# A graph layer and a routed feed-forward on one core: preparation of a batch in another order over its eight steps, and three PSUM banks in place of two for gathered pairs

## The chip, the cores and the metric

The kernel runs on one core of a Trainium2 chip. The metric is the device time of one execution in microseconds (us). The engines are named as in the profile: PE (TensorE matmul), PEld (its weight loads), DVE (VectorE), ACT (ScalarE), POOL (GpSimd), SP (SyncE, which here only issues transfers). PSUM is the memory that matmuls write; it has eight banks, here `ps[:, 0..7, :]`.

## The reference

The input is x, 12500 rows of 256, and 200000 edges (src, dst, weight), sorted by dst.

```
def _L0_gnn_ref(x, W, edge_row, edge_col, edge_val):
    support = jnp.matmul(x, W)
    msgs = support[edge_col] * edge_val[:, None]
    return jax.ops.segment_sum(msgs, edge_row, num_segments=N_NODES)

x = x + _L0_gnn_ref(_layernorm(x, axis=-1), L0_gnn_W, src, dst, edge_weight)
x = x + _L0_ffn_ref(_layernorm(x, axis=-1)[None], gate_w, gate_b, w1, b1, w2, b2)[0]
```

The call of the graph layer has src as edge_row and dst as edge_col: rows are gathered by dst, which is sorted, and summed by src. The second layer sends each row to one of eight experts. Everything is float32.

## The kernel before, in words

The work goes through four stages, one after the other.

**The front** (about 80 to 465 us). Edges lie in 112 chunks of 14 tiles of 128. Each chunk is sorted into buckets by the high part of src (98 blocks). Chunks are taken eight at a time, a half of a sweep (HALF = 8 steps, numbered k = 0 to 7; 14 halves). In each step the kernel does the main work of its own chunk: DVE multiplies the chunk's one-hots by the bucket starts (L945), writes a "ridge" (L950) and reduces the chunk before (L919); PE does the starts of the next chunk (L1579, L1580), the ridge matmuls (L1631) and the sum over one-hots (L1639). Beside it, steps 0 to 6 each do one block of x times W: PE multiplies the block before (L1596, `x_times_w`) and transposes the next one (L1588, `x_transpose`), ACT copies the transposes (L1392), evicts the product (L1355, L1356) and normalizes the next block (L1345), and POOL takes a difference (L673). There is one bank for the transposes and one for the product, so `x_times_w` of a block waits for the eviction of the block before.

Spread over the same eight steps is the preparation of the next half. On DVE: eight one-hots (L858, `one_hot`), seven statistics (L967) and what follows from them (L971, L973), the row counts (L880 to L885, `count_rows`), the table of bucket offsets (L891 to L899, `place_buckets`), the copy of the table of steps (L903, `take_step`) and the scale of the normalization (L815, L817). On PE: eight prefix sums of 14 matmuls (L1548, `prefix`), the totals (L1556), the offsets (L1561) and the steps (L1566). On ACT: the eviction of each prefix sum (L1330, `take_prefix`) and of the totals (L1334). Each engine's queue is in the order in which the Python code emits it, written out by hand in `sort_chunks` (one for DVE, one for PE) and `support` (ACT). Before, steps 0 to 3 have two one-hots and two prefix sums each; step 4 has the totals and four statistics; step 5 the row counts and three statistics; step 6 the offsets and `place_buckets`; step 7 the table of steps and the scale. Each engine waits on counters of the others (a semaphore and a count).

**The gather** (465 to 1182 us). 112 chunks again. For each chunk DVE builds selectors (L1023 to L1033), PE permutes the fields with them (L1658), DVE copies the result (L1044 to L1048), PE spreads the gather index over a tile (L1669), DVE compares it with the row number into a one-hot (L1066, four of 128 x 512), PE multiplies that one-hot by a window of 128 rows of the product (L1680, 32 matmuls of 256 columns, in eight pairs of one PSUM bank each), ACT evicts each pair (L1418), and POOL sends the message rows out to DRAM with four indirect transfers (L692). SP loads the windows (L529, a ring of four). A row buffer of messages is used again after four chunks, when its transfers have landed: `fields` on DVE waits for `g_sent`. PE's order in a chunk is permute of the next chunk, gather of quarters 0, 1 and 2, spread for the next chunk, gather of quarter 3. Before, pair p uses bank 5 + p % 2, and may start once the pair two before it is evicted.

**The bucket sums** (1186 to 2030 us) and **the routed layer** (to the end) are not touched.

Of the kernel before, what the change touches and what calls it, by code (L numbers as in the profile page):

```python
# [5 lines left out]
def bass_gnn_then_top1_ffn(  # L6
# [27 lines left out]
    N, D = x.shape  # L34
# [76 lines left out]
    with ctx:  # L111
# [294 lines left out]
        s_out = [sem(f"s_out{i}") for i in range(QUADS)]  # L406

        block = ctx.enter_context(nc.Block())

        def since(eng, semaphore, count):  # L410

# [381 lines left out]
        def _(dve):  # L793
# [133 lines left out]
            def sort_chunks(it):  # L927
                head = isinstance(it, int) and it == 0
                last = isinstance(it, int) and it == SWEEPS - 1
                for i in range(SWEEP):  # L930
                    c = it * SWEEP + i
                    h, k = i // HALF, i % HALF
                    ahead = not (last and h == 1)
                    if ahead and k < HALF // 2:
                        for n in range(2 * k, 2 * k + 2):

                            one_hot(it * SWEEP + (h + 1) * HALF + n, (1 - h) * HALF + n, a_oh)
                    if k == 0 and not (head and i == 0):
                        place_rows(it * 2 + h - 1)

                    dve.wait_ge(m_off, it * 2 + h + 1)
                    dve.wait_ge(b_start, c + 1)

                    since(dve, b_red, c - 1)
                    nc.vector.tensor_tensor(ohb[:, i, :, :], ohb[:, i, :, :],  # L945
                                            start_h[:, i % 2, :].rearrange("p (a b) -> p a b", a=1).to_broadcast([P, CT, BLOCKS]),
                                            ALU.mult).then_inc(b_prod, 1)

                    since(dve, b_row, c - 1)
                    nc.vector.tensor_scalar(ridge[:, i % 2, :], iota_r[:, :], excl[:, bass.ds(c, 1)], None, ALU.is_ge).then_inc(b_ridge, 1)  # L950
                    if not (head and i == 0):
                        zread(c - 1, (i + 1) % 2)

                    if not ahead:
                        continue
                    g, o = it * 2 + h + 1, 1 - h
                    if k == 5:
                        count_rows(it * 2 + h + 1)
                    if k == 6:
                        place_buckets(it * 2 + h + 1)  # L960
                    if k == 4:
                        dve.wait_ge(s_xin[o], (it + (h + 1) // 2) * 16 + 16)
                        if last:
                            dve.wait_ge(s_xtail, 32)
                    if 4 <= k < 6:
                        for j in range(4 * k - 16, min(4 * k - 12, GB)):
                            nc.vector.bn_stats(stats[:, o, j, :], xin[:, o * GB + j, :])  # L967
                    if k == 5:
                        dve.drain()
                        for j in range(GB):  # L970
                            nc.vector.bn_aggr(mv[:, o, j, :], stats[:, o, j, :])  # L971
                        dve.drain()
                        nc.vector.tensor_scalar(ve[:, o, :], mv[:, o, :, 1], EPS, None, ALU.add).then_inc(s_var, 1)  # L973
                    if k == 7:
                        take_step(it * 2 + h + 1)
                        norm_scale(g, o)
            turns(dve, SWEEPS, sort_chunks)
            zread(CH - 1, (CH - 1) % 2)
# [341 lines left out]
        def _(act):  # L1320
# [48 lines left out]
            def support(it):  # L1369
                head = isinstance(it, int) and it == 0  # L1370
                last = isinstance(it, int) and it == SWEEPS - 1
                for h in range(2):
                    g = it * 2 + h
                    for j in range(HALF):
                        i = h * HALF + j
                        c = it * SWEEP + i
                        ahead = not (last and h == 1)
                        if ahead and j < HALF // 2:
                            take_prefix(it * SWEEP + (h + 1) * HALF + 2 * j, (1 - h) * HALF + 2 * j)
# [12 lines left out]
                        nc.scalar.activation(xTs[:, r * KD:(r + 1) * KD, :],  # L1392
                                             ps[:, 5, 0:D].rearrange("p (k n) -> p k n", k=KD), ACT.Copy).then_inc(s_xts, 1)
                        if ahead and j < HALF // 2:
                            take_prefix(it * SWEEP + (h + 1) * HALF + 2 * j + 1, (1 - h) * HALF + 2 * j + 1)
                        if ahead and j == HALF // 2:
                            take_totals(it * 2 + h + 1)
                        if not (head and h == 0 and j == 0):
                            if j:
                                store_block(n - 1, it, h, j - 1)  # L1400
                            else:
                                store_block(n - 1, it - 1 + h, 1 - h, GB - 1)
                        if j + 1 < GB:
                            normed(n + 1, g, h, j + 1)
                        if j == GB - 1 and not (last and h == 1):
                            root(g + 1, 1 - h, s_var, s_sd)
# [121 lines left out]
        def _(pe):  # L1528
# [72 lines left out]
            def sort_chunks(it):  # L1601
                head = isinstance(it, int) and it == 0
                last = isinstance(it, int) and it == SWEEPS - 1
                for i in range(SWEEP):
                    c = it * SWEEP + i
                    h, k = i // HALF, i % HALF
                    if not (last and i == SWEEP - 1):
                        starts(c + 1, (i + 1) % SWEEP)
                    ahead = not (last and h == 1)
                    j = h * GB + k  # L1610
                    if not (head and i == 0) and k <= GB - 1:
                        x_times_w(it * BU + j - 1, (j + 1) % 2)
                    if ahead and k < HALF // 2:
                        prefix(it * SWEEP + (h + 1) * HALF + 2 * k, (1 - h) * HALF + 2 * k)
                    if k < GB:
                        x_transpose(it * BU + j, j)
                    if ahead and k < HALF // 2:
                        prefix(it * SWEEP + (h + 1) * HALF + 2 * k + 1, (1 - h) * HALF + 2 * k + 1)
# [33 lines left out]
            with pe.If(is_local > 0):  # L1652
# [20 lines left out]
                def gather(s, k, q):  # L1673
                    pe.wait_ge(g_oht, s * PL + q + 1)
                    for pair in range(2 * q, 2 * q + 2):

                        since(pe, g_msg, s * (CW // 2) + pair - 1)
                        for i in range(2):
                            for part in range(2):
                                done = nc.tensor.matmul(ps[:, 5 + pair % 2, i * D:(i + 1) * D], oht[:, k % 2, pair * 2 + i, :],  # L1680
                                                        win[:, k, part * D:(part + 1) * D], start=part == 0, stop=part == 1)
                        done.then_inc(g_m, 1)

# [171 lines left out]
```

## Time and profile before

| | us |
|---|---|
| median of 3 runs | 2866.66 (2864.19 to 2869.06) |
| the profiled execution, own time | 2864.28 |
| its span | 2862.1 |
| PE busy in the span | 2591.4 (91%) |
| PEld busy | 2305.8 (81%) |
| DVE busy | 2229.3 (78%) |
| ACT busy | 1078.2 (38%) |
| POOL busy | 1394.2 (49%) |
| mean granted clock of PE | 0.94 of full |

The profile comes from one execution. Busy time is what an engine's own instructions took; waiting is idle. In the rows, an entry such as `[0.21 <-ACT msg L1418]` is the idle time just before the group and what ended it. A group of several instructions is shown as one row with the time from its first start to its last end; since matmuls overlap in the pipeline, the distance between the starts of two groups says more than the width of one. PEclk is the granted TensorE clock as a share of 2.4 GHz.

### The profile page before, as it was taken

The numbers are of one execution on the slowest core, as the hardware profiler recorded it, in microseconds if no ns is written. First come the engines' busy times: TensorE is split into PE (matmuls) and PEld (weight loads), VectorE is DVE, ScalarE is ACT, GpSimd is POOL, SyncE is SP. The second block draws the span as 40 slices with busy tenths as digits, with TensorE's granted clock in tenths as the row PEclk, the third lists the DMA queues.
The fourth block names the chain that finished last, engine by engine and source line by source line (L and its number), as shares of the span: only waits on it lengthen the run. The fifth ranks groups of instructions, "written<-read, shape, count | busy, mean of one in ns | idle before, by whom it ended". The sixth has DMA issues, their size and how long they took to land.

```text
span 2862.1 us, 61675 instructions
## 1 busy us (share of the span) xinstructions
PE 2591.4 (91%) x18983; PEld 2305.8 (81%) x18984; DVE 2229.3 (78%) x6085; ACT 1078.2 (38%) x2261; POOL 1394.2 (49%) x1365
## 2 busy tenths in 40 slices
PE   2888887999999999799999999999996999999996
PEld 2677776888888888688888888888895878878885
DVE  7888887888888888588888988888554677766675
ACT  0454554666666666300000000000263544554453
POOL 1122223666666666655555555555276243332333
PEclk7899998999999999899999999999855999999998
DMA  4478786999999999998888887888743131220221
GB/s 123 173 267 306 269 319 256 355 359 356 359 357 356 354 362 356 344 373 293 266 267 265 268 264 263 269 262 268 243 165 109 44 113 47 75 79 27 79 76 40
DMA packets 277508, 674.24 MB, mean 236 GB/s; under 512 B 44619, under 2 KB 112860, under 8 KB 277327
## 3 DMA queue, kind: packets, MB, share of 16 engines
q0 software_dynamic: 145920, 469.77, 46.3%
q1 hardware_dynamic: 131407, 202.33, 20.6%
q8 instruction: 80, 1.31, 0.2%
q14 instruction: 101, 0.83, 0.1%
HBM read 351.44 MB, written 376.23 MB: 254 GB/s over the span
## 4 chain that ended last, share of the span: by engine, by line
PE 75%; ACT 9%; DVE 8%; issue 4%; DMA 2%; DVEq 1%; POOL 1%; SPq 0%; ACTq 0%; POOLq 0%
PE ps L1712 30%; PE ps L1680 14%; PE ps L1816 8%; PE ps L1803 6%; ACT msg L1418 5%; PE ps L1669 4%; PE ps L1596 3%; PE ps L1548 3%; PE ps L1765 2%; PE ps L1658 2%; PE ps L1749 1%; ACT h L1500 1%; DMA fin_rows<-buf 1%; ACT hT L1506 1%; PE ps L1639 1%
## 5 line engine op out<-in xcount | busy, mean ns | idle before, releaser
L1712 PE MATMUL ps<-msg 128*128 128x256 f32 x3920 | 848.6, 380 | 15.8 <-DVE msg L1103 15.8
L1712 PEld LDWEIGHTS ps<-msg 128*128 128x128 f32 x3920 | 746.3, 190 | 117.9 <-DVE msg L1103 16.0
L710 POOL DMA_INDIRECT msg<-bounce,take_ring x490 | 489.6, 999 | 356.9 <-issue 353.7
L692 POOL DMA_INDIRECT bounce<-msg,put x448 | 483.9, 1080 | 243.7 <-issue 124.4
L1680 PE MATMUL ps<-win,oht 128*128 128x256 f32 x3584 | 543.5, 294 | 48.5 <-ACT msg L1418 48.5
L1418 ACT ACTIVATE msg<-ps 128x512 f32<-128x512 f32 x896 | 487.4, 596 | 239.2 <-PE ps L1680 239.2
L1103 DVE TENSOR_SCALAR msg<-iota,codes,msg 128x128 f32<-128x128 f32 x1960 | 551.2, 355 | 18.0
L1680 PEld LDWEIGHTS ps<-win,oht 128*128 128x128 f32 x3584 | 458.3, 190 | 94.1 <-ACT msg L1418 85.8
L1066 DVE TENSOR_SCALAR oht<-ps,iota_p 128x512 fp32r<-128x512 f32 x448 | 305.4, 744 | 118.5 <-PE ps L1669 117.5
L1324 ACT ACTIVATE sd<-ve 128x7 f32<-128x7 f32 x28 | 6.0, 214 | 883.0 <-DVE ve L811 883.0
L1816 PE MATMUL ps<-w2p,hT 128*128 128x256 f32 x2304 | 297.3, 288 | 14.1 <-DVE hT L1277 13.9
L1816 PEld LDWEIGHTS ps<-w2p,hT 128*128 128x128 f32 x2304 | 285.3, 195 | 23.4 <-DVE hT L1277 21.3
L1803 PE MATMUL ps<-fxT,w1p 128*128 128x512 f32 x1152 | 272.9, 397 | 15.1 <-issue 11.4
L784 POOL DMA_INDIRECT out_dram<-res,fidx x128 | 141.3, 1104 | 293.4 <-DVE res L1301 234.0
L1803 PEld LDWEIGHTS ps<-fxT,w1p 128*128 128x128 f32 x1152 | 219.3, 192 | 61.9 <-issue 12.1
L673 POOL TENSOR_TENSOR sout<-swhole,sout 128x256 fp32r<-128x256 f32 x98 | 84.7, 865 | 359.9 <-ACT swhole L1356 359.9
L1500 ACT ACTIVATE h<-ps,b1s 128x512 f32<-128x512 f32 x192 | 133.0, 692 | 265.2 <-PE ps L1803 210.4
L1277 DVE TENSOR_TENSOR hT<-h,hT 128x512 fp32r<-128x512 f32 x192 | 128.2, 692 | 115.0 <-ACT hT L1506 112.4
L1099 DVE TENSOR_SCALAR codes<-msg,used 128x4 f32<-128x4 f32 x490 | 121.9, 249 | 63.5 <-DMA msg<-bounce,take_ring 38.8
L1506 ACT ACTIVATE hT<-ps,b1s 128x512 fp32r<-128x512 f32 x192 | 132.9, 692 | 0.0
L759 POOL DMA_INDIRECT buf<-xr,slots x98 | 96.0, 980 | 70.6 <-DVE slots L1222 45.6
L1548 PEld LDWEIGHTS ps<-ohb,from_h 128*128 128x128 f16 x1568 | 84.2, 102 | 55.0 <-issue 25.6
(225 smaller groups left out, 3215.8 us busy)
## 6 DMA issues: line engine op xcount, KB each, us to landing
bounce<-zero SPq DMA_DIRECT2D x13, 3612.0 KB, 15.2
win<-support_dram SPq DMA_DIRECT2D x112, 256.0 KB, 6.0
support_dram<-sout SPq DMA_DIRECT2D x14, 1792.0 KB, 13.7
buf<-zero SPq DMA_DIRECT2D x13, 1280.0 KB, 18.0
fin_rows<-buf SPq DMA_DIRECT2D x32, 520.0 KB, 3.7
xin<-in_x_dram SPq DMA_DIRECT2D x13, 896.0 KB, 6.1
xr<-in_x_dram SPq DMA_DIRECT2D x13, 896.0 KB, 19.3
out_dram<-xr SPq DMA_DIRECT2D x13, 896.0 KB
```

Of the source, the lines that this page charges most:

```text
L692: pool.indirect_dma_start(out=bounce, out_offset=bass.IndirectOffsetOnAxis(ap=put[:, k, r:r + 1], axis=0), in_=msg[:, k * PL + r, :], in_o ...
L710: pool.indirect_dma_start(out=msg[:, slot, :], out_offset=None, in_=bounce, in_offset=bass.IndirectOffsetOnAxis(ap=take_ring[:, i // GB, i ...
L1066: nc.vector.tensor_scalar(oht[:, k % 2, q * K4:(q + 1) * K4, :].rearrange("p c m -> p (c m)"), ps[:, 1 + q, :], iota_p[:, 0:1], None, ALU. ...
L1103: done = nc.vector.tensor_scalar(oh2(slot)[:, k, :], iota_1[:, :], codes[:, i % 2, j, k:k + 1], msg[:, slot, K4 * D + K4 + k:K4 * D + K4 + ...
L1418: nc.scalar.activation(msg[:, k * PL + pair // 2, pair % 2 * 2 * D:(pair % 2 + 1) * 2 * D], ps[:, 5 + pair % 2, :], ACT.Copy).then_inc(g_m ...
L1500: nc.scalar.activation(h32[:, f % 4, :], ps[:, HB[f % 4], :], ACT.Relu, bias=b1s[:, bass.ds(e, 1), f])
L1506: nc.scalar.activation(hT[:, 0, f, :], ps[:, HB[f % 4], :], ACT.Relu, bias=b1s[:, bass.ds(e, 1), f]).then_inc(f_hs, 1)
L1548: done = nc.tensor.matmul(ps[:, 0, 0:BLOCKS], from_h[:, :], ohb[:, r, t, :], start=t == 0, stop=t == CT - 1)
L1680: done = nc.tensor.matmul(ps[:, 5 + pair % 2, i * D:(i + 1) * D], oht[:, k % 2, pair * 2 + i, :], win[:, k, part * D:(part + 1) * D], star ...
L1712: done = nc.tensor.matmul(ps[:, i % 2, 0:D], oh2(slot)[:, k, :], msg[:, slot, k * D:(k + 1) * D], start=j == 0 and k == 0, stop=j == BPL - ...
L1803: last = nc.tensor.matmul(ps[:, HB[f % 4], :], w1p[e][:, a, k, f * P:(f + 1) * P], fxT[:, b, k, :], start=k == 0 and a + b == 0, stop=k == ...
L1816: last = nc.tensor.matmul(ps[:, 5 + i // 2, i % 2 * D:(i % 2 + 1) * D], hT[:, a, f, i * P:(i + 1) * P], w2p[e][:, b, f, :], start=f == 0 a ...
```

## The change

The preparation of the next half is dealt out anew: the one-hots, their prefix sums and their evictions two to each of steps 0 and 1 and one to each of steps 2 to 5; statistics in steps 2 to 5; totals and row counts in step 6; offsets, `place_buckets` and the scale in step 7; the steps' matmul and `take_step` in step 0 of the half itself. In the steps with one prefix sum it stands ahead of the transposes. In step 7 PE waits for the row counts before the starts of the next chunk. In the gather, pairs go through banks 5, 6 and 7.

```
+        AHEAD = ((0, 1), (2, 3), (4,), (5,), (6,), (7,), (), ())
 DVE sort_chunks
-                    if ahead and k < HALF // 2:
-                        for n in range(2 * k, 2 * k + 2):
+                    if ahead:
+                        for n in AHEAD[k]:
                             one_hot(it * SWEEP + (h + 1) * HALF + n, (1 - h) * HALF + n, a_oh)
...
                     nc.vector.tensor_scalar(ridge[...]).then_inc(b_ridge, 1)
+                    if k == 0 and not (head and i == 0):
+                        take_step(it * 2 + h)
                     if not (head and i == 0):
                         zread(c - 1, (i + 1) % 2)
...
-                    if k == 5:
+                    if k == 6:
                         count_rows(it * 2 + h + 1)
-                    if k == 6:
+                    if k == 7:
                         place_buckets(it * 2 + h + 1)
-                    if k == 4:
+                    if k == 2:
                         dve.wait_ge(s_xin[o], (it + (h + 1) // 2) * 16 + 16)
...
-                    if 4 <= k < 6:
-                        for j in range(4 * k - 16, min(4 * k - 12, GB)):
+                    if 2 <= k < 6:
+                        for j in range(2 * k - 4, min(2 * k - 2, GB)):
                             nc.vector.bn_stats(...)
...
                     if k == 7:
-                        take_step(it * 2 + h + 1)
                         norm_scale(g, o)
 ACT support
-                        if ahead and j < HALF // 2:
-                            take_prefix(... + 2 * j ...)
+                        if ahead and AHEAD[j]:
+                            take_prefix(... + AHEAD[j][0] ...)
...
-                        if ahead and j < HALF // 2:
-                            take_prefix(... + 2 * j + 1 ...)
-                        if ahead and j == HALF // 2:
+                        if ahead and len(AHEAD[j]) > 1:
+                            take_prefix(... + AHEAD[j][1] ...)
+                        if ahead and j == 6:
                             take_totals(it * 2 + h + 1)
 ACT evict
-                                                 ps[:, 5 + pair % 2, :], ACT.Copy).then_inc(g_msg, 1)
+                                                 ps[:, 5 + pair % 3, :], ACT.Copy).then_inc(g_msg, 1)
 PE sort_chunks
+                    ahead = not (last and h == 1)
+                    if ahead and k == 7:
+                        pe.wait_ge(m_n4, it * 2 + h + 2)
                     if not (last and i == SWEEP - 1):
                         starts(c + 1, (i + 1) % SWEEP)
...
                         x_times_w(it * BU + j - 1, (j + 1) % 2)
-                    if ahead and k < HALF // 2:
-                        prefix(... + 2 * k ...)
+                    if ahead and AHEAD[k]:
+                        prefix(... + AHEAD[k][0] ...)
+                    if ahead and k == 6:
+                        totals(it * 2 + h + 1, 1 - h)
                     if k < GB:
                         x_transpose(it * BU + j, j)
-                    if ahead and k < HALF // 2:
-                        prefix(... + 2 * k + 1 ...)
-                    if ahead and k == HALF // 2:
-                        totals(it * 2 + h + 1, 1 - h)
-                    if ahead and k == 6:
+                    if ahead and len(AHEAD[k]) > 1:
+                        prefix(... + AHEAD[k][1] ...)
+                    if ahead and k == 7:
                         offsets(it * 2 + h + 1)
-                    if ahead and k == 7:
-                        steps(it * 2 + h + 1)
+                    if k == 0 and not (head and i == 0):
+                        steps(it * 2 + h)
 PE gather
-                        since(pe, g_msg, s * (CW // 2) + pair - 1)
+                        since(pe, g_msg, s * (CW // 2) + (pair - 2 if pair > 2 else (-1, 0, -2)[pair]))
...
-                                done = nc.tensor.matmul(ps[:, 5 + pair % 2, ...
+                                done = nc.tensor.matmul(ps[:, 5 + pair % 3, ...
```

## Rows read from the trace of the kernel before

**Rows 1.** The page's costliest groups: the eviction of a pair.

```profile
L1418 ACT ACTIVATE msg<-ps 128x512 f32<-128x512 f32 x896 | 487.4, 596 | 239.2 <-PE ps L1680 239.2
```

**Rows 2.** Busy time by stage, the gather: window, length, engines, clock, DMA, GB/s.

```profile
480.00:1160.00 680.00, 634.53 (x6658) 581.32 (x6658) 564.72 (x1287) 467.52 (x860) 465.13 (x429) 1.00 0.96 356
```

**Rows 3.** Timeline of PE over one chunk of the gather: start, width, group.

```profile
705.95 1.19 PE L1680 MATMUL ps<-win,oht 128*128 128x256 f32 x8
707.36 1.23 PE L1680 MATMUL ps<-win,oht 128*128 128x256 f32 x8 [0.21 <-ACT msg L1418]
708.80 1.23 PE L1680 MATMUL ps<-win,oht 128*128 128x256 f32 x8 [0.21 <-ACT msg L1418]
709.87 1.07 PE L1669 MATMUL ps<-ident_b,dstc 128*128 128x128 bf16 x16
...
712.29 1.20 PE L1680 MATMUL ps<-win,oht 128*128 128x256 f32 x8
```

**Rows 4.** Timeline of PE over one half of the front, steps 0 to 7.

```profile
271.37 1.09 PE L1596 MATMUL ps<-Ws,xTs 128*128 128x256 f32 x4
...
275.33 1.10 PE L1596 MATMUL ps<-Ws,xTs 128*128 128x256 f32 x4 [0.17 <-ACT swhole L1356]
...
289.89 1.10 PE L1596 MATMUL ps<-Ws,xTs 128*128 128x256 f32 x4 [0.20 <-ACT swhole L1356]
...
292.43 1.10 PE L1596 MATMUL ps<-Ws,xTs 128*128 128x256 f32 x4 [0.38 <-ACT swhole L1356]
...
295.79 0.36 PE L1566 MATMUL ps<-gap,diff 128*128 x2 [0.47 <-DVE gap L899]
...
297.82 1.12 PE L1596 MATMUL ps<-Ws,xTs 128*128 128x256 f32 x4
```

**Rows 5.** Timeline of POOL in the gather, around one long pause.

```profile
651.66 1.44 POOL L692 DMA_INDIRECT bounce<-msg,put  x1 [0.59 <-issue]
655.63 0.97 POOL L692 DMA_INDIRECT bounce<-msg,put  x1 [2.52 <-ACT msg L1418]
...
660.36 0.96 POOL L692 DMA_INDIRECT bounce<-msg,put  x1 [0.30 <-ACT msg L1418]
```

**Rows 6.** Windows of one chunk's length, right after that pause.

```profile
662.68:669.02 6.34, 5.93 (x64) 5.41 (x62) 5.29 (x14) 4.37 (x9) 4.83 (x5) 1.00 0.99 383
669.02:675.36 6.34, 5.91 (x64) 5.42 (x62) 5.28 (x14) 4.35 (x9) 4.35 (x4) 1.00 0.98 369
675.36:681.70 6.34, 5.94 (x64) 5.42 (x62) 5.26 (x14) 4.37 (x9) 4.33 (x4) 1.00 0.99 384
```

**Rows 7.** Windows of 4 us in the front.

```profile
108.00:112.00 4.00, 3.66 (x51) 3.13 (x49) 4.00 (x7) 2.02 (x7) 1.72 (x1) 1.00 1.02 412
...
324.00:328.00 4.00, 3.93 (x30) 3.13 (x27) 3.92 (x9) 0.87 (x3) 0.00 (x0) 0.65 1.03 380
```

**Rows 8.** Step 4 of that half: PE's product and totals, ACT's copy of the totals.

```profile
287.18 1.10 PE L1596 MATMUL ps<-Ws,xTs 128*128 128x256 f32 x4
...
288.34 0.49 PE L1556 MATMUL ps<-last_h,upto 128*98 128x1 f16 x8
...
288.95 0.18 ACT L1334 ACTIVATE tot<-ps 98x8 f32 x1
```

**Rows 9.** Timeline of DVE in steps 5 to 7 of that half and at the turn.

```profile
290.01 0.56 DVE L880 TENSOR_SCALAR n_i<-tot  x1
...
291.10 1.07 DVE L967 BATCH_NORM_STATS2 stats<-xin 128x6 f32<-128x256 f32 x3
...
294.36 0.22 DVE L891 TENSOR_TENSOR_SCAN cumc<-ones,cumc,n 128x8 f32 x1
...
295.58 0.86 DVE L945 TENSOR_TENSOR ohb<-ohb,start_h 128x1372 f16<-128x1372 f16 x1
...
296.90 0.15 DVE L903 CAST step_h<-ps 128x8 f32 x1
...
297.87 1.66 DVE L858 TENSOR_TENSOR ohb<-iota_bh,key 128x1372 f16<-128x1372 f16 x2 [0.47 <-issue]
```

More of the change, by code:

```diff
@@ L1377, in support @@
                         ahead = not (last and h == 1)
-                        if ahead and j < HALF // 2:
-                            take_prefix(it * SWEEP + (h + 1) * HALF + 2 * j, (1 - h) * HALF + 2 * j)
+                        if ahead and AHEAD[j]:
+                            take_prefix(it * SWEEP + (h + 1) * HALF + AHEAD[j][0], (1 - h) * HALF + AHEAD[j][0])
                         if not (last and i == SWEEP - 1):
@@ L1393, in support @@
                                              ps[:, 5, 0:D].rearrange("p (k n) -> p k n", k=KD), ACT.Copy).then_inc(s_xts, 1)
-                        if ahead and j < HALF // 2:
-                            take_prefix(it * SWEEP + (h + 1) * HALF + 2 * j + 1, (1 - h) * HALF + 2 * j + 1)
-                        if ahead and j == HALF // 2:
+                        if ahead and len(AHEAD[j]) > 1:
+                            take_prefix(it * SWEEP + (h + 1) * HALF + AHEAD[j][1], (1 - h) * HALF + AHEAD[j][1])
+                        if ahead and j == 6:
                             take_totals(it * 2 + h + 1)
@@ L1606, in sort_chunks @@
                     h, k = i // HALF, i % HALF
+                    ahead = not (last and h == 1)
+                    if ahead and k == 7:
+                        pe.wait_ge(m_n4, it * 2 + h + 2)
                     if not (last and i == SWEEP - 1):
                         starts(c + 1, (i + 1) % SWEEP)
-                    ahead = not (last and h == 1)
                     j = h * GB + k
@@ L1612, in sort_chunks @@
                         x_times_w(it * BU + j - 1, (j + 1) % 2)
-                    if ahead and k < HALF // 2:
-                        prefix(it * SWEEP + (h + 1) * HALF + 2 * k, (1 - h) * HALF + 2 * k)
+                    if ahead and AHEAD[k]:
+                        prefix(it * SWEEP + (h + 1) * HALF + AHEAD[k][0], (1 - h) * HALF + AHEAD[k][0])
+                    if ahead and k == 6:
+                        totals(it * 2 + h + 1, 1 - h)
                     if k < GB:
                         x_transpose(it * BU + j, j)
-                    if ahead and k < HALF // 2:
-                        prefix(it * SWEEP + (h + 1) * HALF + 2 * k + 1, (1 - h) * HALF + 2 * k + 1)
-                    if ahead and k == HALF // 2:
-                        totals(it * 2 + h + 1, 1 - h)
-                    if ahead and k == 6:
+                    if ahead and len(AHEAD[k]) > 1:
+                        prefix(it * SWEEP + (h + 1) * HALF + AHEAD[k][1], (1 - h) * HALF + AHEAD[k][1])
+                    if ahead and k == 7:
                         offsets(it * 2 + h + 1)
-                    if ahead and k == 7:
-                        steps(it * 2 + h + 1)
+                    if k == 0 and not (head and i == 0):
+                        steps(it * 2 + h)
                     if k == 0:
@@ L1675, in gather @@
                     for pair in range(2 * q, 2 * q + 2):
-                        since(pe, g_msg, s * (CW // 2) + pair - 1)
+                        since(pe, g_msg, s * (CW // 2) + (pair - 2 if pair > 2 else (-1, 0, -2)[pair]))
                         for i in range(2):
                             for part in range(2):
-                                done = nc.tensor.matmul(ps[:, 5 + pair % 2, i * D:(i + 1) * D], oht[:, k % 2, pair * 2 + i, :],
+                                done = nc.tensor.matmul(ps[:, 5 + pair % 3, i * D:(i + 1) * D], oht[:, k % 2, pair * 2 + i, :],
                                                         win[:, k, part * D:(part + 1) * D], start=part == 0, stop=part == 1)
```

## The prediction, made before the changed kernel was run

> **What bounds the kernel now.** I read the page's costliest groups first, then the busy time of the two touched stages, then the timeline of each engine inside one chunk of the gather and one half of the front. In the gather ACT evicts a pair in 0.60 us and then stands idle until PE has finished the next one [rows 1]. No engine is full there: PE is busy 634.53 of 680 us, but the transfers are at 0.96 of their time and move 356 GB/s [rows 2]. PE's idle time is spent before the bank that ACT is emptying [rows 3]: the two take turns, each waiting for the other. The reader should see three near limits close together, PE, DVE (564.72 of 680) and the transfers, and that what PE waits for is a bank.
>
> In the front a half takes 297.82 - 271.37 = 26.45 us on PE in an undisturbed half [rows 4]. A step with two prefix sums takes 3.96 (271.37 to 275.33), one with none 2.54 (289.89 to 292.43). In both PE ends up waiting for ACT's eviction of the product (swhole, 0.17 to 0.38 us): the ring of product, transposes, copy, eviction sets the pace of steps 0 to 5. In steps 6 and 7 together PE needs 5.39 us (292.43 to 297.82), well over what its own matmuls need, because it follows DVE's counts and tables (0.47 before the steps' matmul, for one).
>
> **The gather, part by part.** One group of eight matmuls (two pairs) that waits for nothing takes 1.07 us (708.80 to 709.87); the two that are followed by a wait take 1.41 and 1.44 to the next start. So PE loses 0.34 + 0.37 = 0.71 us in a chunk, and the chunk takes 6.34 (705.95 to 712.29) [rows 3]. With a third bank pair p waits for pair p - 3. PE needs 0.535 us for a pair. The old ring is 1.42 us for two pairs; that same latency spread over three is 0.47, less than PE's 0.535, so the wait is gone. At the seam between chunks pairs 0 and 1 of the next chunk still follow their bank by two, but the permute stands between. The wait removed is worth 0.71 x 111 = 79 us if nothing else is in the way: a chunk of 5.63 us.
>
> What is late next? DVE needs 564.72 / 680 x 6.34 = 5.27 us a chunk, below 5.63. POOL: four transfers of 0.96 us busy and 0.30 us between them are 5.04, and 5.5 with the one issue in a chunk that takes 1.44 [rows 5]; also below. The transfers: a chunk moves 356 GB/s x 6.34 us = 2.26 MB [rows 2]. How fast can these same transfers go? The trace has a place that shows it. At 652 us POOL pauses (2.52 us idle) and then issues one transfer every 1.26 us, so a backlog must be worked off [rows 5]. While it is, the transfers move 383, 369 and 384 GB/s, mean 379, at 0.98 to 0.99 of their time [rows 6]. At 379 GB/s a chunk needs 2.26 / 0.379 = 5.96 us. That is more than PE's 5.63 or DVE's 5.27, so I take the transfers as the new bound: each chunk saves 6.34 - 5.96 = 0.38, and 111 of them save 42 us; with the loads of the first windows and a ramp at a lower clock I take 41. The wait shows up at DVE's `fields`, which waits for `g_sent` of four chunks back; select and the next one-hots queue behind it there, and PE waits for those. The ring of four (4 x 5.96 us) is longer than the way from fields to the landing of the last row, so the transfers should not run dry: no second cost.
>
> The ends: if the saturated share is what limits and it is 1.00, a chunk costs 0.96 x 6.34 = 6.09 us, a gain of 28. The front reaches 412 GB/s at share 1.02 [rows 7] with larger transfers; at 400 the chunk would need 5.65 and PE's bound be reached, a gain of 77 to 79. I take 379 since it is the same mix of transfers in the same stage, and keep 28 and 79 as ends.
>
> A rule speaks against any gain here. The Trainium skill (DMA: Bandwidth & Descriptors, "Where 436 GB/s comes from") puts the HBM side of a core's transfers at about 358 GB/s; by it the gather's 356 would be full already, and the sum would hold no gain in that stage. The rows differ from it: 412 GB/s for 4 us and 384 for a whole chunk's length.
>
> **The front, part by part.** The change neither adds nor removes an instruction of any size; it adds one wait and moves the rest.
> - Steps 0 to 5. Before: 21.06 us (271.37 to 292.43). After: two steps at 3.96 and four with one prefix sum. One such step lies between 2.54 and 3.96; I take the middle, 3.25, which gives 20.92. A gain of 0.14. The load on DVE is more even, but it was not what held these steps.
> - Steps 6 and 7, before 5.39. After, row counts can only start once the totals of the same step have been made and copied. In step 4 before, that was 288.95 + 0.18 - 287.18 = 1.95 us after the start of the product; the totals (0.49 wide) now stand ahead of the transposes and push ACT's copy back by some 0.35: 2.30 [rows 8]. Row counts take 1.09 (290.01 to 291.10). Then come DVE's multiply, PE's ridge and sum and the next product, which took 297.82 - 295.58 = 2.24 us [rows 4, 9]. Sum 5.63 to 5.70: a loss of 0.3. In it PE stands idle for over 1 us at the new wait ahead of the starts of step 7, with the offsets' matmul and the ridge queued behind it.
> - The first one-hot of the next step 0. `place_buckets` (294.36 to 295.58, 1.22) now follows the multiply of step 7 in place of preceding it. From that multiply the first one-hot comes after 2.29 us in the row, of which 0.47 is the loop turn and 0.07 the moved table; with `place_buckets` that is 1.75 + 1.0 = 2.75, plus 0.8 for the one-hot itself [rows 9]. PE wants it 2.24 + 0.93 = 3.17 us after the multiply and gets it after 3.55: 0.4 lost, and none if `place_buckets` is quicker without POOL beside it.
> - The table of steps. It was done in step 7; now the steps' matmul (0.36), the copy on DVE (0.15) and two handovers stand between PE's second prefix sum and its ridge in step 0, some 0.65 us [rows 4, 9], of which 0.2 to 0.3 is covered by the wait for swhole. PE loses 0.4, with the ridge, the sum and the next starts queued behind.
> - x arrives by SP's queue in the same place; statistics ask for it two steps earlier, some 9 us into the half, and the load was issued before the half began. No cost.
>
> Sum for a half: -0.14 + 0.3 + 0.4 + 0.4 = about 0.9 us, bounds 0 (every hand-over hidden) and 1.6. There are 13 such halves: 11 us slower, 0 to 20. Below nothing, to -7, if the more even load ends the dips of PE's clock that I see in about half of the halves (0.65 granted over 324 to 328, right after steps 6 and 7 with their idle time [rows 7]).
>
> **Sum.** -41 + 11 = -30 us. Against the profiled execution's own 2864.28 (span 2862.1 and 2.2 around it) that is 2834; the median lies 2.4 above the profiled run, so I expect a median of 2837.
>
> **The rivals.**
> - The gather reaches PE's bound. For it: share 1.02 and 412 GB/s in the front. Against: with a backlog this very mix did no more than 384. Time: 2866.7 - 79 + 11 = 2799. Chance 0.15.
> - The transfers are full already; the third bank only moves the wait from PE to `fields`. For it: 0.96 busy now. Against: 379 GB/s held over three chunks. It decides wherever the gather gives less than the front's 11 us, that is where a chunk stays above 6.24 us. The front's loss then stands alone: 2866.7 + 11 = 2878, slower. Chance 0.08. (The skill's 358 GB/s would give this one.)
> - The clock. PE's longer idle stretch around step 7 makes its clock fall in every half and not in half of them: 1 us more in some 6 halves and 6 us on the forecast, 2843. Chance 0.12; the front better than I think, with no loss at all: 2826, chance 0.1.
> - The third bank does not take the wait away, because the seam's two pairs still follow by two: then half of the 0.71 stays, a chunk takes 5.98, and nothing is seen of it behind the transfers: same time as the forecast, 2837. Chance 0.05, with the forecast's sign.
>
> **How the numbers follow.** The forecast itself has 0.5; its own range is 2822 to 2850. The range for 8 in 10 reaches to PE's bound on one side (2799) and to the share limit with the forecast front (2866.7 - 28 + 11 = 2850) with some of the clock's 6 us on the other: 2799 to 2855. About 0.2 % (6 us) is what a measurement of this kernel can tell from no change. Faster by more: all but the second rival and a corner of mixed cases, 0.88. Within: 0.05. Slower: 0.07.
>
> **What would show it.** In the gather's timeline of PE the waits of 0.21 us for ACT's msg are gone; the chunk's length is 5.96, not 6.34 or 5.63; the GB/s of the stage is about 379; DVE waits at L1044 for bounce transfers. If the GB/s goes to 400, the transfers' limit is wrong; if it stays at 356 with waits at `fields`, the second rival holds. In the front the distance between two halves is 0.9 us longer, PE waits at the starts of step 7 for L885, at the first prefix sum of step 0 for L858 and at the ridge of step 0 for L903. Were the halves shorter than 26.45, my reading of the front would be wrong.

## The result and the profile after

| | us |
|---|---|
| the change, median of 22 runs | 2870.97 (2866.16 to 2874.47) |
| before, median of 22 runs beside it | 2864.43 (2862.66 to 2871.14) |
| ratio, 95 % interval | 1.0017 (1.0011 to 1.0024) |
| span of the profiled execution after | 2869.8 |

The forecast was 2837, faster by 1 %. By the medians the kernel became 6.5 us slower, by the ratio 4.9 (3.2 to 6.9). The front lost about what it was to lose; the gather gave 5 us where 41 were expected.

**The gather after.** First the busy time by stretch: window, length, PE, PEld, DVE, ACT, POOL, the granted clock, the share of the transfers, GB/s.

```profile
480.00:1160.00 680.00, 637.82 (x6759) 584.68 (x6757) 573.36 (x1307) 450.52 (x872) 491.02 (x434) 1.00 0.95 359
500.00:600.00 100.00, 95.83 (x1050) 89.95 (x1050) 87.93 (x198) 69.51 (x136) 74.92 (x69) 1.00 0.99 385
540.00:560.00 20.00, 18.65 (x194) 16.87 (x193) 16.91 (x39) 12.92 (x26) 14.68 (x13) 1.00 0.99 387
600.00:700.00 100.00, 93.25 (x987) 84.76 (x986) 83.44 (x191) 65.56 (x128) 71.79 (x64) 1.00 0.95 361
720.00:740.00 20.00, 18.71 (x197) 17.13 (x196) 16.24 (x37) 13.45 (x27) 14.36 (x13) 1.00 0.95 357
```

The whole stage moves 359 GB/s, as before (356, [rows 2]). But it does not do so evenly: up to 600 us it is 385 at 0.99 of the transfers' time, then about 360 at 0.95. The chunks differ too. The permute of a chunk starts at these times, six chunks apart:

```profile
502.87 0.68 PE L1663 MATMUL ps<-fld,sel 128*128 128x80 bf16 x14
...
535.20 0.68 PE L1663 MATMUL ps<-fld,sel 128*128 128x80 bf16 x14
```

That is (535.20 - 502.87) / 6 = 5.39 us a chunk, well below the 6.33 of before. From 541 us on a chunk takes 6.31 in the mean. Next the timeline of PE over one chunk (start, width, group), and the two `fields` of DVE that frame it.

```profile
705.93 3.14 PE L1685 MATMUL ps<-win,oht 128*128 128x256 f32 x24
709.29 1.07 PE L1674 MATMUL ps<-ident_b,dstc 128*128 128x128 bf16 x16 [0.22 <-DVE msg L1051]
710.17 1.20 PE L1685 MATMUL ps<-win,oht 128*128 128x256 f32 x8
711.52 0.68 PE L1663 MATMUL ps<-fld,sel 128*128 128x80 bf16 x14 [0.15 <-DVE fld L1036]
712.26 0.97 PE L1685 MATMUL ps<-win,oht 128*128 128x256 f32 x6
```

```profile
708.79 0.17 DVE L1047 CAST dstc<-ps 128x16 bf16<-128x16 f32 x1 [1.02 <-DMA bounce<-msg,put]
...
715.12 0.17 DVE L1047 CAST dstc<-ps 128x16 bf16<-128x16 f32 x1 [1.02 <-DMA bounce<-msg,put]
```

The first three quarters, 24 matmuls, now run as one group: the two waits of 0.21 us for the bank [rows 3] are gone. Yet the chunk is 712.26 - 705.93 = 6.33 us, against 6.34 before. The time that was spent at the bank is spent at `fields`: 1.02 us before each, for a transfer of four chunks back. The page's group of these matmuls, first of the kernel before and then of the changed one, has 48.5 and 4.8 us of idle time, 0.3 of the latter ended by ACT:

```profile
L1680 PE MATMUL ps<-win,oht 128*128 128x256 f32 x3584 | 543.5, 294 | 48.5 <-ACT msg L1418 48.5
L1685 PE MATMUL ps<-win,oht 128*128 128x256 f32 x3584 | 486.8, 289 | 4.8 <-ACT msg L1421 0.3
```

Over the stage the waits are (engine, line, what for: us in total, times, longest):

```profile
DVE dstc L1047 <- DMA bounce<-msg,put: 100.6, 100, 1.2
...
PEld ps L1685 <- ACT msg L1421: 12.6, 66, 0.2
```

**The end of the gather** says what kind of limit this is. The timeline of POOL, first of the kernel before and then of the changed one, and below it one window inside the changed kernel's pause:

```profile
1186.61 1.04 POOL L710 DMA_INDIRECT msg<-bounce,take_ring  x1 [3.87 <-issue]
```

```profile
1178.57 0.96 POOL L694 DMA_INDIRECT bounce<-msg,put  x1 [0.30 <-issue]
1191.36 1.04 POOL L712 DMA_INDIRECT msg<-bounce,take_ring  x1 [11.82 <-issue]
```

```profile
1184.00:1186.00 2.00, 0.00 (x0) 0.00 (x0) 0.00 (x0) 0.00 (x0) 0.00 (x0) 0.50 0.06 25
```

After the last scatter (an indirect transfer of message rows) has been issued, the next stage waits 11.82 us (3.87 before). This wait until the last row has landed is called the drain below. In it the transfers are at 0.06 of their time, which is one engine of sixteen, and 25 GB/s: at 1184 us one transfer engine still works off a backlog, and fifteen are idle. With that, the gather from its first permute to the first gather-back was 465.16 to 1186.61 = 721.5 us before and is 475.12 to 1191.36 = 716.2 after. The last scatter is issued 13 us earlier in the stage than before, 9.7 of them won by the start of the thirteenth chunk, and the longer drain takes 8 back.

**The front after.** The same line of DVE twice, eleven halves apart; first the changed kernel, then the kernel before.

```profile
110.32 0.17 DVE L905 CAST step_h<-ps 128x8 f16<-128x8 f32 x1 [0.39 <-PE ps L1569]
...
420.91 0.17 DVE L905 CAST step_h<-ps 128x8 f16<-128x8 f32 x1 [1.33 <-PE ps L1569]
```

```profile
105.67 0.15 DVE L903 CAST step_h<-ps 128x8 f16<-128x8 f32 x1
...
406.11 0.15 DVE L903 CAST step_h<-ps 128x8 f32 x1
```

A half takes (420.91 - 110.32) / 11 = 28.24 us, and before (406.11 - 105.67) / 11 = 27.31: 0.93 more, where 0.9 was forecast. With the twelfth and last distance, which is short in the changed kernel (to 445.91, and to 432.32 before), it is 27.97 and 27.22: 0.75 more. The gather's first permute comes 475.12 - 465.16 = 10.0 us later. The timeline of PE at the seam between two halves shows where it lies.

```profile
269.19 1.10 PE L1599 MATMUL ps<-Ws,xTs 128*128 128x256 f32 x4 [0.43 <-ACT swhole L1359]
...
273.00 0.22 PE L1582 MATMUL ps<-upto,ident_h 128*128 128x98 f16 x1 [1.36 <-DVE n_h L887]
...
274.12 0.27 PE L1636 MATMUL ps<-step_h,ridge 128*128 x4 [0.53 <-DVE ridge L952]
...
274.97 1.75 PE L1599 MATMUL ps<-Ws,xTs 128*128 128x256 f32 x4
276.51 1.35 PE L1551 MATMUL ps<-ohb,from_h 128*128 128x98 f16 x14
...
279.92 0.26 PE L1636 MATMUL ps<-step_h,ridge 128*128 x4 [0.49 <-issue]
...
280.76 1.10 PE L1599 MATMUL ps<-Ws,xTs 128*128 128x256 f32 x4
...
284.74 1.10 PE L1599 MATMUL ps<-Ws,xTs 128*128 128x256 f32 x4 [0.17 <-ACT swhole L1359]
...
287.94 1.10 PE L1599 MATMUL ps<-Ws,xTs 128*128 128x256 f32 x4 [0.39 <-ACT swhole L1359]
```

Steps 6 and 7 are 274.97 - 269.19 = 5.78 us (5.39 before), with PE idle for 1.36 us at the new wait. Step 0 has its wait at the ridge, 0.49. A step with one prefix sum takes 287.94 - 284.74 = 3.20.

In this half the granted clock is 0.50 from 276 to 278 us, in step 0. The turn before it runs at full clock (1.00 from 246.84 to 252.19) and shows a wait more, for the first one-hot:

```profile
246.84 1.13 PE L1599 MATMUL ps<-Ws,xTs 128*128 128x256 f32 x4
248.60 0.80 PE L1551 MATMUL ps<-ohb,from_h 128*128 128x98 f16 x14 [0.64 <-DVE ohb L860]
...
251.33 0.29 PE L1636 MATMUL ps<-step_h,ridge 128*128 x4 [0.51 <-issue]
```

The next product starts at 252.19, so step 0 takes 5.35 us; in the kernel before, the step 0 that starts at 244.54, also at full clock, takes 4.13. Over eleven halves (110 to 421 us) PE's new waits are these (us in total, times, longest): for the row counts, at the ridge of step 0, for the first one-hot.

```profile
PE ps L1582 <- DVE n_h L887: 14.1, 11, 1.4
...
PE ps L1636 <- issue: 5.3, 11, 0.5
...
PE ps L1551 <- DVE ohb L860: 2.3, 5, 0.7
```

### The profile page after: what moved, and what is told of

It is laid out like the page before. It is cut to its first block, busy times and chain, and to the rows that moved or that the text cites. A ratio compares the mean times of both kernels' runs of the same rounds, so it can differ in the third digit from the quotient of the medians.

```text
span 2869.8 us, 61682 instructions
## 1 busy us (share of the span) xinstructions
PE 2583.8 (90%) x18983; PEld 2304.8 (80%) x18984; DVE 2244.4 (78%) x6085; ACT 1053.1 (37%) x2261; POOL 1424.0 (50%) x1365
## 4 chain that ended last, share of the span: by engine, by line
PE 59%; DMA 15%; DVE 9%; issue 7%; ACT 7%; POOL 1%; DVEq 1%; ACTq 0%; SPq 0%; POOLq 0%
PE ps L1717 30%; DMA bounce<-msg,put 13%; PE ps L1821 8%; PE ps L1808 6%; PE ps L1599 3%; PE ps L1551 3%; PE ps L1770 2%; ACT msg L1421 2%; PE ps L1685 2%; PE ps L1754 1%; ACT h L1503 1%; ACT hT L1509 1%; DMA fin_rows<-buf 1%; PE ps L1663 1%; ACT sout L1358 1%
## 5 line engine op out<-in xcount | busy, mean ns | idle before, releaser
L694 POOL DMA_INDIRECT bounce<-msg,put x448 | 505.2, 1128 | 209.2 <-ACT msg L1421 137.7
L1421 ACT ACTIVATE msg<-ps 128x512 f32<-128x512 f32 x896 | 463.1, 606 | 249.5 <-PE ps L1685 249.5
L1685 PE MATMUL ps<-win,oht 128*128 128x256 f32 x3584 | 486.8, 289 | 4.8 <-ACT msg L1421 0.3
L1685 PEld LDWEIGHTS ps<-win,oht 128*128 128x128 f32 x3584 | 444.9, 190 | 17.7 <-ACT msg L1421 12.6
L675 POOL TENSOR_TENSOR sout<-swhole,sout 128x256 fp32r<-128x256 f32 x98 | 91.5, 934 | 363.1 <-ACT swhole L1359 363.1
L1674 PE MATMUL ps<-ident_b,dstc 128*128 128x128 bf16 x1792 | 120.4, 221 | 21.9 <-DVE msg L1051 19.9
L1599 PE MATMUL ps<-Ws,xTs 128*128 128x256 f32 x392 | 112.5, 412 | 25.7 <-ACT swhole L1359 25.4
L1674 PEld LDWEIGHTS ps<-ident_b,dstc 128*128 128x128 bf16 x1792 | 101.1, 98 | 42.7 <-DVE msg L1051 41.9
```

The lines of the kernel that those rows point to most:

```text
L694: pool.indirect_dma_start(out=bounce, out_offset=bass.IndirectOffsetOnAxis(ap=put[:, k, r:r + 1], axis=0), in_=msg[:, k * PL + r, :], in_o ...
L1599: done = nc.tensor.matmul(ps[:, 6, 0:D], xTs[:, r * KD + k, :], Ws[:, k, :], start=k == 0, stop=k == KD - 1)
L1674: done = nc.tensor.matmul(ps[:, 1 + q, i * P:(i + 1) * P], dstc[:, k, c:c + 1].to_broadcast([P, P]), ident_b[:, :], start=True, stop=True)
L1685: done = nc.tensor.matmul(ps[:, 5 + pair % 3, i * D:(i + 1) * D], oht[:, k % 2, pair * 2 + i, :], win[:, k, part * D:(part + 1) * D], star ...
```

## The experiments

The theory after the result: in the gather there are two limits at the same pace, the banks (PE and ACT in turns) and one late transfer engine; taking away one leaves the other. The rivals: the two parts of the change disturb each other; the memory side is full for all engines alike; the third bank does not help as such.

**1. The banks alone** (kernel before):

```
-                        since(pe, g_msg, s * (CW // 2) + pair - 1)
+                        since(pe, g_msg, s * (CW // 2) + (pair - 2 if pair > 2 else (-1, 0, -2)[pair]))
-   ps[:, 5 + pair % 2, ...      (PE and ACT)
+   ps[:, 5 + pair % 3, ...
```

> Front as before, three PSUM banks for the pairs. Theory A (transfers limit the gather at about 357 GB/s once the ring of four chunks is full; the front's new order costs 12 us): the chunk stays at 6.33 us, DVE waits about 1 us a chunk for the bounce transfers, and the kernel is 5 to 10 us faster than before (2855 to 2860), all of it from the first chunks and less a longer drain at the end. Theory B (the third bank brings nothing or costs something by itself and the front is neutral): the same as before or slower, 2864 to 2871.

2860.55 us beside 2865.05, ratio 0.9983 (0.9974 to 0.9993): 4.5 us. DVE's `fields` in it:

```profile
707.34 0.17 DVE L1044 CAST dstc<-ps 128x16 bf16<-128x16 f32 x1 [1.03 <-DMA bounce<-msg,put]
```

The chunk is 6.33 us and the stage 716.6. The new order of the front has no part in the gather's small gain.

**2. The order alone** (changed kernel with the two lines above put back):

> The new order of the front, two banks as before. Theory A: halves of 28.2 us in place of 27.3, 12 us slower than before (2876), more than the whole change. Theory B (front neutral): 2864 to 2866.

2874.33 beside 2865.05, ratio 1.0029 (1.0019 to 1.004): 9.3 us slower. The two parts add up to +4.8 us, beside 6.5 for the whole change; the intervals overlap. That leaves no sign of a disturbance of the one by the other.

**3 and 4. Lighter windows**, with three banks (on run 1) and with two (on the kernel before). After the first four chunks the window loads take 64 of 512 columns, so that the messages are made of old values; this part of the computation is left out.

```
-                        sp.dma_start(win[:, k, :].bitcast(f32), support_dram[bass.ds(at, P), :])...
+                        wide = 2 * D if isinstance(it, int) and it == 0 else 64
+                        sp.dma_start(win[:, k, 0:wide].bitcast(f32), support_dram[bass.ds(at, P), 0:wide])...
```

> Front as before, three banks; after the first four chunks only 64 of 512 columns of each window are loaded (so the messages use old values for the rest). That takes 0.23 of the 2.26 MB a chunk off the transfers. Theory A (transfers limit the chunk): the chunk falls to between PE's bound of 5.63 and 5.75 us, 65 to 79 us faster than before, if what is taken off weighs on the engine that limits. Theory C (something else holds the chunk at 6.33 with three banks, a loop of fixed latency through DVE's fields, PE, ACT and POOL): the chunk stays above 6.2.

> The kernel before with the same light windows (values as in the run before). Theory A: with two banks PE and ACT take turns, so the chunk stays at 6.34 us and the time at 2864 plus or minus 3, though the transfers fall to some 320 GB/s. If it were faster by more than 5 us, the transfers were already limiting before the change.

Three banks: 2787.38 us, ratio 0.9725 (0.9707 to 0.9742). Two banks: 2843.59, ratio 0.9921 (0.9903 to 0.9939). The total times mislead here: with two banks the gather is unchanged and the total still falls by 21 us, so that much comes from the stages behind it, probably because rows of other values are routed there (this was not traced). That was not foreseen, and the expectation of the total for two banks missed by it. Read by the stage alone, three banks give 462.70 to 1127.94 = 665.2 us, two give 466.05 to 1187.52 = 721.5, exactly that of the kernel before. The windows of the stage, three banks and two:

```profile
480.00:1100.00 620.00, 610.01 (x6665) 574.88 (x6663) 564.97 (x1290) 444.84 (x861) 489.33 (x430) 1.00 0.90 351
```

```profile
480.00:1100.00 620.00, 578.83 (x6074) 530.41 (x6075) 515.19 (x1172) 425.80 (x783) 424.02 (x392) 1.00 0.82 321
```

With two banks, transfers at 0.82 of their time change nothing: the banks hold the chunk at 6.33 us by themselves. With three the chunk is 5.84 us, where 5.63 to 5.75 was expected, and DVE still waits for a transfer:

```profile
703.00 0.17 DVE L1045 CAST dstc<-ps 128x16 bf16<-128x16 f32 x1 [0.56 <-DMA bounce<-msg,put]
...
708.84 0.17 DVE L1045 CAST dstc<-ps 128x16 bf16<-128x16 f32 x1 [0.53 <-DMA bounce<-msg,put]
```

It waits at a share of 0.90 and 351 GB/s. So the limit is neither the sum of bytes per second nor all sixteen engines: it is reached while a tenth of their time is free.

**5. Which rows the late engine carries** (on run 1). In the last three chunks each partition's rows are sent or left out after a code of its number, one of eight left out; the output lacks these rows.

```
+            link(nc.vector.tensor_scalar(mk_i[:, 1 + r:2 + r], mk_i[:, 0:1], at, None, ALU.arith_shift_right))
...
+            for c in range(CH - 3, CH):
+                link(nc.vector.tensor_tensor(place[:, c * PL:(c + 1) * PL], place[:, c * PL:(c + 1) * PL], mk_f[:, 1:5], ALU.add))
```

> Three banks, front as before; in the last three chunks one row in eight isn't sent, row by row chosen so that the place of the missing row in an engine's eight tells which partitions that engine serves (the output lacks those rows). Theory A1 (one of the 16 transfer engines is slower than the others and everything waits for it once the ring of four is full): after the last issue on POOL one engine alone still works for 7 us or more, at 1/16 of the transfers' busy share, and its missing rows form one pattern. Theory A2 (all engines share one limit, about 357 GB/s): all engines end together, and the last transfers land within 5 us of the last issue.

One run, 2864.42 us (beside 2864.66). Between the last issue and the next stage there are 9.88 us, and again one engine works; the transfers of 1176 to 1184 us by queue (packets, MB, share of sixteen engines):

```profile
q0 software_dynamic: 50, 0.15, 4.9%
```

In the trace's list of packets, which isn't shown here, those of that stretch follow one another without a gap and come eight to a transfer, with exactly one left out in each (a packet of 4 bytes in its place): the last, the last, the first, the last of the eight for the four planes of a chunk. Only one set of partitions has that code: 16 to 19 and 48 to 51. Their packets last some 160 ns, like those of the others, so this engine isn't slower at a row. The Trainium skill (DMA: Bandwidth & Descriptors, "The descriptor swizzle") gives engine e, for e from 0 to 7, the partitions 4e to 4e + 3 and the four that lie 32 higher; the marked rows agree, with e = 4. The Trainium skill (DMA: Bandwidth & Descriptors, "Latency and other measured facts") names engines 7 and 15 as usually the slower ones, and there the measurement differs: counted by the swizzle, the late one here is engine 4.

**6 and 7. The statistics earlier, and nothing else of the new order** (kernel before; 7 adds the third bank). They stand in steps 2 to 4 in place of 4 and 5.

```
-                    if k == 4:
+                    if k == 2:
                         dve.wait_ge(s_xin[o], ...)
-                    if 4 <= k < 6:
-                        for j in range(4 * k - 16, min(4 * k - 12, GB)):
+                    if 2 <= k < 5:
+                        for j in range(2 * k - 4, GB if k == 4 else 2 * k - 2):
-                    if k == 5:
+                    if k == 4:
                         dve.drain()
```

> Kernel before, two banks, with one part of the idea alone: the seven statistics and what follows from them (L967 to L973) go from steps 4 and 5 to steps 2, 3 and 4; nothing else moves. Theory F1 (before, steps 6 and 7 are late because DVE has 4.4 us of work in step 5; the changed kernel took this away but put two round trips between engines in its place): 1.2 us less in each of 13 halves, 12 to 16 us faster than before. Theory F2 (the front's time is set by the ring of product and eviction alone, and moving DVE's work does nothing): within 3 us of before.

> The run before with three banks. If both parts add up: 4 to 7 us more, 17 to 23 us faster than before, so about 2845. If the gather's transfers absorb what the front gives (a theory against it), no more than 5 us faster than before.

2853.29 us beside 2864.66, ratio 0.9961 (0.9948 to 0.9974): 11.4 us faster. With three banks 2848.51, ratio 0.9943 (0.9931 to 0.9955). DVE's copy of the table, twelve halves apart:

```profile
103.79 0.15 DVE L903 CAST step_h<-ps 128x8 f16<-128x8 f32 x1
...
419.87 0.15 DVE L903 CAST step_h<-ps 128x8 f16<-128x8 f32 x1
```

A half is 316.08 / 12 = 26.34 us. In the kernel before the same twelve halves take 105.67 to 432.32, 27.22 each. One element of the new order is thus worth -0.88 a half, a little less than the 1.2 expected. A part of it is the clock: of the twelve halves three have a granted clock of 0.94 and the others 1.00, where before five have 0.89 to 0.95. The halves at 0.99 or 1.00 alone take 26.01 in the mean, and 26.63 before, so the move itself gives about 0.6. What the change adds to it, totals and row counts later and the tables across the turn, costs the whole of +0.75 over the same twelve halves and this gain too.

**8 to 11. The unused rows put on the late engine.** A chunk has about seven rows of 128 unused in each plane, at the last partitions. Rows 120 to 123 and 124 to 127 change places with partitions 16 to 19 and 48 to 51 (LO and HI), so that the late engine has almost nothing to send. The rows that it gives up now lie in partitions 120 to 127, whose engines had fewer rows to carry than the others before.

```
+    LO, HI = 16, 48
+            pieces = ((0, LO, 0), (LO, LO + 4, 120), (LO + 4, HI, LO + 4), (HI, HI + 4, 124), (HI + 4, 120, HI + 4),
+                      (120, 124, LO), (124, 128, HI))
+            for a, z, row in pieces:
+                if z > a:
+                    count(iota_pb[:, a:z], [[1, z - a]], base=row)
...
+                    count(iota_r[:, PL * a:PL * z], [[1, PL * (z - a)]], base=PL * row)
...
+            link(nc.vector.tensor_scalar(planeno[:, :, :], planeno[:, :, :], moved[:, 0:1], None, ALU.add))
```

Run 11 is the changed kernel with it, run 9 the kernel before with it, run 8 is run 7 with it, run 10 is run 7 with LO, HI = 0, 32: the same swap, on another engine.

> The changed kernel, with the rows of a chunk laid out so that its last 8 of 128, of which 7 are mostly unused and not sent, lie in partitions 16 to 19 and 48 to 51, those of the transfer engine that the marked run found late; same bytes, same count of issues. Theory A1 (that engine limits the gather): the chunk falls from 6.33 to between 5.63 and 5.85 us, the transfers end within 5 us of the last issue, 60 us faster or more than before, 2790 to 2810. Theory A2 (one limit for all engines together): 6.33 us, 2871.

> The kernel before (two banks, its own front) with the rows laid out as in the first run. Theory A1: PE and ACT still take turns at 6.34 us a chunk, so nothing is gained: 2864 plus or minus 3. That would show that the third bank is worth its 70 us only with the late engine relieved, and the relief only with the third bank.

> Statistics early and three banks, with the same layout of rows. Theory A1: the gain of the layout on top of 2848, so 2770 to 2790. Theory A2: 2848.

> As the run before, but the unused rows go to partitions 0 to 3 and 32 to 35, another engine's. Theory A1: the late engine keeps its eight rows, so nothing is gained: 2848 plus or minus 4, chunk 6.33 us. If this one gains as well, the layout helps in some other way than by relieving one engine.

| run | banks | rows on | us beside 2865.94 | ratio | gather stage |
|---|---|---|---|---|---|
| 9, order of before | 2 | late engine | 2865.04 | 1.0 (0.9991 to 1.0009) | 721.4 |
| 11, the change | 3 | late engine | 2841.47 | 0.991 (0.9895 to 0.9925) | 690.4 |
| 10, statistics early | 3 | another engine | 2847.2 | 0.9929 (0.9914 to 0.9944) | 716.2 |
| 8, statistics early | 3 | late engine | 2815.9 | 0.9826 (0.9809 to 0.9842) | 685.7 |

The windows of run 11 at three places of the stage, then one of run 10:

```profile
500.00:600.00 100.00, 98.49 (x1102) 94.34 (x1100) 91.83 (x213) 73.86 (x144) 76.20 (x72) 1.00 0.99 387
700.00:800.00 100.00, 96.00 (x1014) 87.76 (x1013) 85.85 (x199) 68.34 (x134) 72.00 (x66) 1.00 0.97 374
900.00:1000.00 100.00, 95.92 (x1022) 88.02 (x1020) 86.87 (x196) 67.60 (x132) 72.38 (x66) 1.00 0.96 369
```

```profile
700.00:800.00 100.00, 93.21 (x987) 84.75 (x986) 84.03 (x192) 65.18 (x127) 71.37 (x63) 1.00 0.94 357
```

The swap alone gives nothing with two banks (run 9). The bank alone gives 4.5 us (run 1). Both together give 31 us in the gather (721.4 to 690.4), and only when the relieved engine is the late one: run 10, with as many bytes and the same swap, stays at 357 GB/s and gives nothing over run 7. That one engine was the limit is shown. What its relief changes is not the height of the burst, which the changed kernel reaches too (385 over 500 to 600 us), but what comes after it. Run 11 over the next 100 us, where the changed kernel has 361 GB/s:

```profile
600.00:700.00 100.00, 96.14 (x1031) 88.50 (x1029) 87.75 (x197) 67.48 (x131) 72.75 (x67) 1.00 0.98 385
```

The relief is smaller than expected, though: 2790 to 2810 us was expected of run 11, with chunks of 5.63 to 5.85 us and a drain under 5, and 2770 to 2790 of run 8. The rate falls to 369 GB/s; the 2.26 MB of a chunk [rows 2] at 369 to 374 GB/s are 6.0 to 6.1 us; and the pause at the end of the stage is still long:

```profile
1162.48 1.04 POOL L720 DMA_INDIRECT msg<-bounce,take_ring  x1 [10.58 <-issue]
```

In that pause the rows go out at the rate of about four engines and then of two and one, at some 160 ns a row: behind the first late engine stand the next. Which these are wasn't found out. Run 8 beats both kernels, by 50 us against before and by 55 against the change (2815.9 and 2870.97, which weren't measured side by side).

## Why the prediction was wrong, step by step

- **PE's waits for the bank go.** Right: PE's idle time before the gather's matmuls is down to 4.8 us, 0.3 of it for ACT; three quarters run without a stop. PE's bound was put too high at 5.63: while nothing else held it, up to 535 us, a chunk took 5.39.
- **The transfers are late next, and the wait is DVE's at `fields`.** Right in place: 100 waits of 1.0 us.
- **"At 379 GB/s a chunk needs 5.96 us": this step failed.** The gather's term was -41 and measures -5. The 379 GB/s of [rows 6] were read off three chunks after a pause and taken for a sustained rate. Such a stretch can't show the slowest engine, since nothing waits for it while there is room in the ring of four chunks. The changed kernel shows the same burst (385 over 500 to 600 us) and then the sustained 357 to 361, which is one chunk in 6.31 us for the latest engine. The mean share of 0.96 in [rows 2] was read as four per cent of room; for one engine there was next to none (6.31 us a chunk where 6.33 was the pace). Runs 1, 9 and 11 show it together: each relief alone gives 5 us or nothing, both give 31.
- **"The ring of four is longer than the way to the landing, so the transfers should not run dry: no second cost."** For fifteen engines wrong: they do run dry (0.95), because the ring is held by the sixteenth. The end of the stage was put at nothing; the drain grew from 3.87 to 11.82 us and takes 8 us out of the stage's gain.
- **The front.** The sum of the terms was 0.96 a half, taken as 0.9; measured are 0.93 over eleven halves and 0.75 over twelve. Its terms: steps 6 and 7 +0.39 (0.24 to 0.31 worked out, 0.3 taken); a step with one prefix sum 3.20 (3.25). The table of steps makes its wait where it was said (0.5 at the ridge, 0.4 forecast). The first one-hot makes PE wait in five of eleven halves, 0.2 to 0.7 us each, 0.2 a half in the mean where 0.4 was forecast; `place_buckets` took 0.76 us in place of 1.22, the case named as free of cost (and the prediction had counted 1.0 for it). At the turn at full clock step 0 is 1.2 us longer than before, where 0.8 was forecast for both terms. So the places and the sign are right, the total somewhat by luck, as errors in the terms offset each other. Over all halves run 2 gives 9.3 us (11 forecast).
- **The rivals.** "The transfers are full already" is what happened, with 0.08 for it: its place, its sign and its mark (waits at `fields`, 356 GB/s) hold; its 2878 was too slow by 7, of which 5 us are the gather's gain. It was given a small chance because of the burst. The clock rival isn't borne out: from 110 to 446 us the clock falls in six of twelve halves, before in five, and the granted clock over 100 to 432 us is 0.97 in both kernels.
- **The sum of bytes.** The Trainium skill's 358 GB/s for the memory side (DMA: Bandwidth & Descriptors, "Where 436 GB/s comes from") would have given a nearer time, but not the reason: the changed kernel moves 385 GB/s over 500 to 600 us, and run 11, with one engine relieved, 385 to 387 over 500 to 700.

Open: why the engine of partitions 16 to 19 and 48 to 51 is late. It has the rows of eight partitions like the others and packets of the same length; the gaps between its packets, or what else it carries, weren't told apart. Nor was it tried why the banks' pace (6.34) and that engine's (6.31 in the mean) are so close; nothing here says that it is more than a coincidence.

## What to carry to other kernels

A transfer over all sixteen engines is done when the last of them is, so the mean share and the mean GB/s hide a limit; look at the drain where the issuing has ended, and count how many engines still work. A rate read after a pause is a burst, and holds only until the ring of buffers is full: take the sustained rate unless the slowest engine is known. Where removing one wait leaves a chunk's length as it was to 0.01 us, two limits run at one pace, and only removing both shows what either is worth.

## What the runs showed of the hardware that had not been expected

- One transfer engine falls behind though it has no more rows to carry than others: after 112 chunks it works until the end of a pause of 11.8 us, in which the others are done by about 1183 us, under 4 us after the last issue. Almost emptying it raises the rate after the burst from 357 to 361 GB/s to 385 at first (600 to 700 us) and 369 to 374 later.
- An indirect transfer's rows go to engines by partition, also when the rows' addresses are scattered: partitions 16 to 19 and 48 to 51 share one.
- Window loads of 64 in place of 512 columns shortened the chunk from 6.33 to 5.84 us, 0.49. If the 128 rows of a window are spread evenly, one engine carries 8 rows of 1792 bytes less, 14.3 KB; at 4128 bytes in 160 ns that is an estimate of 0.55 us. So the window loads count against the same engine as the messages.
